# Two norms as two fused VectorE instructions a block, and new tables for the middle and last steps

### What is the reference?

```python
x = x + conv(group_norm(x))                     # 3x3, 128 -> 128 channels
t = to_tokens(x)                                # 1024 tokens an image
v = ln(t)
def attn(v):
    q = ring_of_cosines(heads(v) + rx_theta)    # 16 heads of 8
    ctx = softmax(q @ q.T / sqrt(8)) @ q
    x1 = ln(v + ctx @ w_comb.T + b_comb) * g1 + beta1          # the first norm
    z = cos(x1[..., :8]) * cos(ry_theta)
    f = relu(z @ w1.T + b1) @ w2.T + b2
    return ln(x1 + f) * g2 + beta2                             # the second norm
t = t + attn(v)
t = t + top_2_of_8_experts(ln(t))               # the third norm
```

### What was edited?

The first and second norm get gain and offset on VectorE. `centre_half` computes (source - mean) * gain in one instruction a block and needs no power; `x1_half` computes centred * rstd + offset, and `x2_half` centred * rstd + tokens, in another. GpSimd's passes `scale_x1`, `bias_x1` and `add_x2` go; it keeps the powers, the shift of the angles, the residual biases and the mixing of experts. The feature angles of the middle steps get one more small multiplication. The tables of the middle and last steps are laid anew; in `FIRST_PARTS` only `centre_1` is added. The tables not shown below change in the same manner as `FINISH_PARTS`.

```diff
@@ -105,22 +105,22 @@
 
 
 JOBS = in_order(
-    in_pieces("finish", "project", 1, (25, 4), (26, 4), (27, 4), (28, 4)),
-    in_pieces("conv", "conv", 0, (4, 4), (5, 3), (6, 3), (7, 3), (8, 4), (9, 3), (10, 7)),
-    in_pieces("finish", "project", 0, (17, 4), (18, 5), (19, 3), (20, 4)),
+    at_groups("finish", "expert_bias", (46, 0, 0), (49, 1, 0)),
+    in_pieces("finish", "project", 0, (17, 6), (18, 2), (19, 5), (20, 3)),
     at_groups("finish", "hidden", (13, 0, 0), (14, 0, 1), (15, 0, 2), (16, 0, 3)),
-    at_groups("finish", "turn_gates", (45, 0, 0)),
+    experts_at(43, 44, 47, 48, 50, 53, 54, 55, 56, 57, 58, 59, 60, 61, 62, 63),
     at_groups("finish", "hidden", (21, 1, 0), (22, 1, 1), (23, 1, 2), (24, 1, 3)),
-    in_pieces("finish", "combine", 1, (2, 4)),
-    in_pieces("conv", "conv", 1, (29, 3), (30, 4), (31, 5), (32, 4), (33, 4), (34, 4), (35, 3)),
-    at_groups("finish", "turn_tokens", (36, 0, 0), (37, 1, 0)),
+    in_pieces("conv", "conv", 1, (29, 5), (30, 2), (31, 3), (32, 6), (33, 4), (34, 4), (35, 3)),
+    in_pieces("finish", "combine", 1, (2, 3), (3, 1)),
     at_groups("finish", "route", (38, 0, 0)),
-    at_groups("conv", "tokens", (39, 0, 0), (41, 1, 0)),
     at_groups("keys", "key", (40, 0, 0), (42, 1, 0)),
     at_groups("finish", "features", (12, 0, 0)),
-    at_groups("finish", "expert_bias", (46, 0, 0), (49, 1, 0)),
-    experts_at(43, 44, 47, 48, 50, 53, 54, 55, 56, 57, 58, 59, 60, 61, 62, 63),
-    in_pieces("attend", "combine", 0, (51, 2), (52, 2)))
+    at_groups("finish", "turn_gates", (45, 0, 0)),
+    in_pieces("attend", "combine", 0, (51, 2), (52, 2)),
+    at_groups("finish", "turn_tokens", (36, 0, 0), (37, 1, 0)),
+    in_pieces("conv", "conv", 0, (4, 3), (5, 3), (6, 4), (7, 4), (8, 7), (10, 4), (11, 2)),
+    at_groups("conv", "tokens", (39, 0, 0), (41, 1, 0)),
+    in_pieces("finish", "project", 1, (25, 5), (26, 5), (27, 2), (28, 4)))
 
 FIRST_JOBS = in_order(
     at_groups("attend", "place", (5, 0, 1), (7, 1, 1), (20, 2, 0), (21, 3, 0), (31, 2, 1), (33, 3, 1)),
@@ -133,9 +133,9 @@
     at_groups("second", "tokens", (9, 2, 0), (23, 3, 0)),
     at_groups("conv", "tokens", (44, 0, 0), (57, 1, 0)))
 
-TOGETHER = (4, 6, 8, 10, 17, 19, 25, 27, 29, 34, 51)
+TOGETHER = (4, 8, 10, 17, 26, 32, 34)
 FIRST_TOGETHER = (12, 14, 16, 18, 34, 36, 38, 40, 48, 50, 52, 54, 58)
-LAST_TOGETHER = (1, 32)
+LAST_TOGETHER = (48,)
 
 
 
@@ -143,25 +143,25 @@
 
 
 LAST_JOBS = in_order(
-    in_pieces("finish", "combine", 1, (2, 4)),
-    in_pieces("half0", "project", 0, (46, 6), (47, 10)),
-    at_groups("finish", "hidden", (15, 1, 0), (16, 1, 1), (17, 1, 2), (18, 1, 3)),
     at_groups("finish", "turn_gates", (36, 0, 0)),
-    at_groups("half0", "features", (41, 0, 0)),
-    in_pieces("finish", "project", 1, (19, 8), (20, 8)),
     at_groups("finish", "turn_tokens", (26, 0, 0), (28, 1, 0)),
+    at_groups("finish", "hidden", (16, 1, 0), (17, 1, 1), (18, 1, 2), (19, 1, 3)),
+    at_groups("half0", "route", (55, 0, 0)),
     at_groups("finish", "route", (29, 0, 0)),
     in_pieces("half0", "combine", 0, (33, 4)),
-    experts_at(35, 37, 39, 40, 48, 49, 50, 51, 52, 56, 57, 59),
-    in_pieces("finish", "project", 0, (13, 7), (14, 9)),
-    at_groups("finish", "expert_bias", (42, 0, 0), (54, 1, 0)),
+    in_pieces("half0", "project", 0, (46, 16)),
     at_groups("half0", "turn_tokens", (53, 0, 0)),
+    at_groups("half0", "features", (41, 0, 0)),
+    at_groups("finish", "hidden", (11, 0, 0), (12, 0, 1), (12, 0, 2), (13, 0, 3)),
+    at_groups("finish", "features", (10, 0, 0)),
+    at_groups("finish", "expert_bias", (44, 0, 0), (54, 1, 0)),
+    at_groups("half0", "turn_gates", (60, 0, 0)),
     at_groups("half0", "hidden", (42, 0, 0), (43, 0, 1), (44, 0, 2), (45, 0, 3)),
-    at_groups("finish", "features", (9, 0, 0)),
-    at_groups("half0", "route", (55, 0, 0)),
-    at_groups("half0", "turn_gates", (60, 0, 0)),
-    at_groups("half0", "expert_bias", (62, 0, 0)),
-    at_groups("finish", "hidden", (10, 0, 0), (11, 0, 1), (11, 0, 2), (12, 0, 3)))
+    in_pieces("finish", "project", 1, (20, 12), (21, 4)),
+    at_groups("half0", "expert_bias", (61, 0, 0)),
+    in_pieces("finish", "project", 0, (14, 6), (15, 10)),
+    experts_at(35, 37, 39, 40, 47, 49, 50, 51, 52, 56, 57, 59),
+    in_pieces("finish", "combine", 1, (2, 1), (3, 3)))
 
 
 PRODUCTS = ("late60", "late61", "attended0", "attended1", "late70", "late71", "e00", "e01", "e10", "e11", "e20", "features",
...
 FINISH_PARTS = {
     "context": (0,),
-    "moments_half_1": (3,),
+    "moments_half_1": (4,),
+    "centre_half_1": (4,),
     "normalise_half_1": (5,),
     "cosines": (5, 7, 7, 7),
     "stack": (9,),
-    "moments_2": (21, 22, 29),
-    "normalise_2": (27, 33),
-    "moments_3": (28, 28, 34),
-    "normalise_3": (32, 36),
-    "split_half": (37, 52),
+    "moments_2": (21, 21, 31),
+    "centre_2": (25, 33),
+    "normalise_2": (26, 33),
+    "moments_3": (26, 27, 34),
+    "normalise_3": (33, 34),
+    "split_half": (38, 53),
     "rank": (39, 40, 41),
     "weigh": (42,),
     "gates": (43,),
     "exponentials": (44,),
-    "turn_image": (61, 4),
+    "turn_image": (58, 7),
 }
...
@@ -1447,26 +1454,6 @@
                 nc.gpsimd.tensor_tensor(group_rstd[:, 1:2], group_rstd[:, 0:1], minus_half[:, 0:1],
                                         ALU.pow).then_inc(group_rstd_ready, 1)
 
-            def scale_x1(at, half):
-
-                part = of(at).normed1[:, blocks_of(half), :]
-                pool.wait_ge(normed1_ready, 2 * at + (half + 1))
-                nc.gpsimd.tensor_tensor(part, part, everywhere(gain1), ALU.mult).then_inc(x1_scaled, 1)
-
-            def bias_x1(at, half):
-
-                part = of(at).normed1[:, blocks_of(half), :]
-                pool.wait_ge(x1_scaled, 2 * at + (half + 1))
-                nc.gpsimd.tensor_tensor(of(at).x1_bias[:, blocks_of(half), :], part, everywhere(offset1_bias),
-                                        ALU.add).then_inc(x1_bias_ready, 1)
-
-            def add_x2(at, phase, half):
-                part = normed2[:, blocks_of(half), :]
-                pool.wait_ge(normed2_ready, 2 * at + (half + 1))
-                link(nc.gpsimd.tensor_tensor(part, part, everywhere(gain2), ALU.mult))
-                nc.gpsimd.tensor_tensor(x2[:, blocks_of(half), :], part, tokens[phase][:, blocks_of(half), :],
-                                        ALU.add).then_inc(x2_ready, 1)
-
             def mix(at, stages, base, where, blk):
 
                 tiles = of(at)
@@ -1510,13 +1497,9 @@
                     pool.wait_ge(halves_ready, SECOND)
                     bias_residuals(0, 0, 0)
                     bias_residuals(0, 0, 1)
-                finish_phase, keyed_phase = ((phase + OFFSET[stage]) % UNROLL for stage in ("finish", "keys"))
+                keyed_phase = (phase + OFFSET["keys"]) % UNROLL
                 if "finish" in stages:
-                    scale_x1(finish, 0)
-                    bias_x1(finish, 0)
                     layer_rstd(1, finish, 1)
-                    scale_x1(finish, 1)
-                    bias_x1(finish, 1)
                 if "keys" in stages:
                     if "finish" in stages:
                         pool.wait_ge(feature_ready, finish + 1)
@@ -1527,16 +1510,12 @@
                     bias_residuals(keyed, keyed_phase, 1)
                 if "finish" in stages:
                     layer_rstd(2, finish, 0)
-                    add_x2(finish, finish_phase, 0)
                     layer_rstd(2, finish, 1)
                     layer_rstd(3, finish, 0)
-                    add_x2(finish, finish_phase, 1)
                     layer_rstd(3, finish, 1)
                 if "half0" in stages:
 
                     layer_rstd(1, LAST, 0)
-                    scale_x1(LAST, 0)
-                    bias_x1(LAST, 0)
                 if "finish" in stages:
                     mix(finish, stages, base, where, 0)
                 if "conv" in stages:
@@ -1715,13 +1694,30 @@
                                                    rstd[:, layer, blk:blk + 1], ALU.subtract, ALU.mult)
                 return last
 
-            def add_x2(at, blocks):
-
-                part = of(at).normed2[:, blocks, :]
-                by_block = gain2[:, :].unsqueeze(1).broadcast_to([128, blocks.stop - blocks.start, C])
-                link(nc.vector.tensor_tensor(part, part, by_block, ALU.mult))
-                nc.vector.tensor_tensor(of(at).x2[:, blocks, :], part, tokens[at % UNROLL][:, blocks, :],
-                                        ALU.add).then_inc(x2_ready, 1)
+            def centre_half(layer, at, half, source, target, gain, quarters=range(4)):
+
+                dve.wait_ge(stats_ready[layer], 2 * at + (half + 1))
+                for blk in range(4 * half + quarters.start, 4 * half + quarters.stop):
+                    last = nc.vector.scalar_tensor_tensor(target[:, blk, :], source[:, blk, :], token_stats[:, layer, blk, 0:1],
```

(112 more changed lines are left out.)

### Where does the old version spend its time?

The page is one execution under the profiler, slowest core; times in us unless marked ns, Lnnn a source line. Parts: engine busy times, 40 slices in busy tenths (PEclk is TensorE's granted clock), DMA queues, the critical chain, the costliest instruction groups (busy, mean ns, idle before and its releaser), DMA issues.

```text
span 579.1 us, 15102 instructions; the slowest of 8 cores (577.9 to 579.1 us)
## 1 busy us (share of the span) xinstructions
PE 538.6 (93%) x6374; PEld 187.7 (32%) x6374; DVE 408.3 (70%) x1100; ACT 508.6 (88%) x604; POOL 186.2 (32%) x234
## 2 busy tenths in 40 slices
PE   8998997999889999999998998999989889989998
PEld 3432221322223333323222432232214322422575
DVE  4786948968885876776765877655755478486786
ACT  2159999999999998999999999999998899889752
POOL 5110102034046014126865024048710412454140
PEclk9999999999999999999999999999999999999999
DMA  4410010004320000033021000240210000000021
GB/s 133 104 36 2 2 37 1 1 8 129 126 75 1 1 3 1 1 108 113 26 71 17 2 3 0 75 130 18 87 25 2 2 2 1 2 1 1 8 40 40
DMA packets 23556, 20.77 MB, mean 36 GB/s; under 512 B 13808, under 2 KB 16056, under 8 KB 23488
## 3 DMA queue, kind: packets, MB, share of 16 engines
q1 hardware_dynamic: 22480, 19.29, 11.5%
q10 hardware_dynamic: 1008, 0.51, 0.4%
HBM read 11.34 MB, written 8.39 MB: 34 GB/s over the span
## 4 chain that ended last, share of the span: by engine, by line
PE 54%; ACT 29%; DVE 12%; POOL 3%; issue 1%; DMA 1%; SPq 0%; DVEq 0%
ACT probs L1301 28%; PE sums_acc L890 21%; PE bank L903 9%; PE scores L869 8%; PE bank L782 7%; PE scores L903 3%; DVE block_stats L1703 1%; PE scores L782 1%; PE sums_acc L903 1%; DMA ident<-in_identity 1%; POOL rstd L1440 1%; DVE context L1714 1%; PE scores L763 1%; DVE normed L1714 1%; PE bank L939 1%
## 5 line engine op out<-in xcount | busy, mean ns | idle before, releaser
L1301 ACT ACTIVATE probs<-scores 128x1024 f32<-128x1024 f32 x512 | 479.7, 1059 | 22.7 <-PE scores L869 21.0
L890 PE MATMUL sums_acc<-probs,values 128*32 128x512 f32 x2048 | 264.9, 603 | 2.2 <-DVE sums L1952 1.9
L869 PE MATMUL scores<-keys_queries 32*128 32x512 f16 x1024 | 101.2, 384 | 25.2 <-ACT probs L1301 23.6
L869 PEld LDWEIGHTS scores<-keys_queries 32*128 32x128 f16 x1024 | 26.0, 91 | 158.9 <-ACT probs L1301 129.6
L890 PEld LDWEIGHTS sums_acc<-probs,values 128*32 128x32 f32 x2048 | 44.3, 108 | 75.3 <-issue 63.0
L1438 POOL TENSOR_TENSOR variance<-token_stats,eps 128x4 f32<-128x4 f32 (+1 forms) x33 | 10.3, 311 | 156.4 <-DVE token_stats L1706 148.6
L1476 POOL TENSOR_TENSOR hidden<-hidden 128x512 f32<-128x512 f32 x22 | 28.7, 1303 | 68.8 <-DVE x L2047 47.9
L2051 DVE TENSOR_TENSOR hidden<-bank,gates_unscaled 128x512 f32<-128x512 f32 x44 | 30.3, 688 | 22.4 <-PE bank L903 22.2
L782 PE MATMUL bank<-padded,w_conv 128*128 128x512 f16 x162 | 39.7, 384 | 0.0
L903 PE MATMUL bank<-w_expert,normed 128*32 128x512 f16 x540 | 37.4, 379 | 1.6 <-DVE hidden L2051 1.6
L1440 POOL TENSOR_TENSOR rstd<-variance,minus_half 128x4 f32<-128x4 f32 (+1 forms) x33 | 32.4, 981 | 2.6
(11 more groups left out here) (372 smaller groups left out, 654.7 us busy)
## 6 DMA issues: line engine op xcount, KB each, us to landing
key_rows<-turned SPq DMA_DIRECT2D x12, 256.0 KB
query_rows<-turned SPq DMA_DIRECT2D x12, 256.0 KB
keys_queries<-key_rows SPq DMA_DIRECT2D x12, 256.0 KB
keys_queries<-query_rows SPq DMA_DIRECT2D x12, 256.0 KB
image<-in_x SPq DMA_DIRECT2D x3, 512.0 KB, 3.6
out_image<-image_out SPq DMA_DIRECT2D x32, 32.0 KB, 1.9
sums<-in_conv_w SPq DMA_DIRECT2D x1, 576.0 KB, 6.1
image<-in_x SPq DMA_DIRECT2D x2, 256.0 KB, 3.3
```

Source lines behind the costliest of these rows:

```text
L869: last = nc.tensor.matmul(scores[pair % 3][:, head % 2 * HALF:(head % 2 + 1) * HALF], keys[rows, quad, 128 * blk:128 * (blk + 1)], queries ...
L890: last = nc.tensor.matmul(sums_acc[STRIP * head:STRIP * (head + 1), :], values[:, blk, 8 * (quad // 2) + 2 * head + quad % 2, :], probs[:, ...
L1301: nc.scalar.activation(probs[:, at % RING, :], scores[at % 3][:, :], ACT.Exp, scale=SCORE_SCALE).then_inc(probs_ready, 1)
```

### How fast was the old version?

| what | before |
|---|---|
| time, median of 3 runs | 582.22 us (580.94 to 582.33) |
| the profiled execution's own time | 580.99 us |
| its span, slowest core (all: 577.9 to 579.1) | 579.1 us |
| TensorE matmul busy | 538.6 us (93%) |
| ScalarE busy | 508.6 us (88%) |
| VectorE busy | 408.3 us (70%) |
| GpSimd busy | 186.2 us (32%) |
| granted TensorE clock | 1.0 on every core |
| chain that ended last, by engine | TensorE 54%, ScalarE 29%, VectorE 12%, GpSimd 3% |

### What was expected?

The prediction took the kernel as a race between ScalarE and TensorE, with ScalarE's 21.0 us of waiting for scores as the ceiling of the gain. It summed 582.2 - 3 = 579.2 us, range 575.0 to 583.6.

### Faster or slower?

Change in run time: +0.27%.

| what | before | after |
|---|---|---|
| median, 14 runs of each | 582.3 us | 583.68 us |
| ratio after to before | | 1.0027, 95% interval 1.0018 to 1.0036 |
| the profiled execution's own time | 580.99 us | 584.22 us |
| its span, slowest core | 579.1 us | 582.4 us |
| spans of the other cores | 577.9 to 578.6 | 578.9 to 582.1 |

What follows compares the result with a forecast made beforehand.

Steps and rivals of the forecast that it cites:

- VectorE has room for it: Over the whole span VectorE gets about 16.5 us more, some 4 us per step of about 125 us, and has room.
- the 96 instructions: Fused VectorE instructions replacing 48 old normalisations (17.0 us) in three images of sixteen blocks; 349 ns each, 33.5 us.
- About 3 us out of 21.0: Better spacing of TensorE's unchanged work wins back about 3 us of the 21.0 us that ScalarE waits for scores.
- GpSimd's latency on the second norm: Second norm: nearly 3 us less latency a half, almost hidden at 340 to 360 us (ScalarE busy 19.10 of 20).
- two stretches of the third: 440 to 460 us (ScalarE busy 16.90 of 20) and 500 to 520 us (16.13): losses only TensorE's spacing can win back.
- The rival that the forecast named: Shared bank emptied late by VectorE: 0.6 us in each of four steps, 1 us in the last, 585.6 us; slower 0.21.

### Why was the prediction wrong?

The forecast was 579.2 us, 3 us faster, in a range of 575.0 to 583.6. Measured were 583.68 against 582.3 us, slower with a ratio of 1.0027 (1.0018 to 1.0036).

The main cause is the end of the first attention step. The second instruction of the first norm, four times on VectorE, 1.14 us, stands there ahead of the save of the attention sums, which TensorE needs to go on. On the slowest core TensorE's idle time grew from 0.81 to 1.99 us, and after it the granted clock fell to its lower level, 1.2 GHz, on seven of eight cores in the profiled execution. With these four instructions put behind the save, and nothing else changed, the kernel took 580.78 us, 0.9995 of the kernel before (0.9981 to 1.0008), with every clock at 1.000 in the profiled execution and no such dip in any run compared. With a delay of that size put into the kernel before, it took 584.57 us, 1.0052 of it. With eight products of zeros in the wait, which left VectorE's save as late as it was, no core had the dip and the time was 581.61 us, 1.0008 of the kernel before.

**"VectorE has room for it": the step that failed.** The extra work was sized rightly (33.5 us forecast for the 96 instructions, 32.6 us measured), and VectorE is busy for 72% of the span. But an average says nothing of the instruction that follows. At this boundary 1.14 us of VectorE turned into 1.2 us more idle time on TensorE. The forecast looked at the middle and last tables, which the diff changes much, and not at the first one, which changes by one line: its entry for the second instruction stayed where the old normalisation had been, though it now means GpSimd's part too. The new code with the old tables, in an arrangement that was not tuned, shows the same at the shared bank: four centrings of 3.00 us in all stood there ahead of its emptying, TensorE waited 1.74 us, and the kernel took 589.9 us, 5.0 us more on cores at full clock than with the new tables.

**The clock was not in the sum.** The page before showed full clock throughout, and the forecast took that as given. After, in the runs compared, 72 of 104 core spans have a clock below 0.999. By means over these core spans the wait alone costs a core 1.0 us (579.1 us at full clock, against 578.1 us with the four instructions behind the save), and the fallen clock 1.3 us more (580.4 us). The rest of the change is worth 0.3 us of gain (578.1 against 578.4 us before), so a core with the dip is 2.0 us slower, 580.4 against 578.4 us.

**Eight cores, and the slowest counts.** The median time rose by 1.4 us, less than these 2.0 us. Likely that is because the slowest core was disturbed by something else in many runs, more of them before than after. In the session of the experiments, 10 of 20 runs of the kernel before had two neighbouring cores at 0.995 (one run had four) and took 581.9 to 582.7 us, the others 580.4 to 580.9 us. In the session of the result 11 of 13 runs before took 582.1 to 582.7 us, the other two 580.7 and 580.9 us; after, 8 of 13 had a core at 0.995 or lower, and the other five took 582.2 to 583.2 us, again about 2 us more than the undisturbed ones before.

**"About 3 us out of 21.0": mis-sized, by the runs 0.3 us.** That time is won and lost where ScalarE waits for scores held at the boundary too: on core 5 it waited 2.16 us for them there after, and not at all before. Core 3, whose clock held in both profiled executions, gives the steps apart. The windows after run from the start of one save at a step's end to the next (busy PE, PEld, DVE, ACT, POOL in order):

```profile
162.90:289.30 126.40, 123.23 (x1416) 40.13 (x1420) 93.09 (x237) 119.11 (x129) 37.95 (x51) 1.00 0.11 34
289.30:410.70 121.40, 116.28 (x1388) 36.66 (x1384) 85.64 (x211) 119.40 (x131) 38.96 (x51) 1.00 0.15 41
410.70:537.20 126.50, 114.50 (x1471) 37.67 (x1467) 83.16 (x249) 116.45 (x128) 30.91 (x46) 1.00 0.05 12
```

Before, the same three took 125.2, 122.0 and 127.6 us. So 0.6 and 1.1 us were won in the second and third of them, and the first of the three, which comes behind the boundary, gave back 1.2 us. That little was to be had from GpSimd's latency on the second norm fits the 0.6 us of the second, in which the forecast had looked at it. The forecast had placed the gain in two stretches of the third. At 440 to 460 us nothing was won: between 432 and 460 us ScalarE on core 3 waited 4.4 us for scores before and 4.5 us after. At 500 to 520 us about 1 us was, 4.7 us of waits ending between 495 and 521 us before and 3.7 us after. There the longest wait of TensorE in the attention steps of before, for the bank, is gone (TensorE's timeline before, core 3):

```profile
512.99 0.83 PE L903 MATMUL bank<-w_expert,normed 128*32 128x512 f16 x12 [1.59 <-DVE hidden L2051]
```

The 1.2 us that the first of the three gave back are no matter of the boundary itself, as with the four instructions put behind the save it took 126.4 us too. Nearly all of them are two waits in its last quarter, where ScalarE had none before. ScalarE's timeline before, then after, core 3:

```profile
249.11 43.92 ACT L1301 ACTIVATE probs<-scores 128x1024 f32<-128x1024 f32 x46
```


```profile
256.68 20.52 ACT L1308 ACTIVATE probs<-scores 128x1024 f32<-128x1024 f32 x22
277.83 1.94 ACT L1308 ACTIVATE probs<-scores 128x1024 f32<-128x1024 f32 x2 [0.63 <-PE scores L876]
280.40 9.82 ACT L1308 ACTIVATE probs<-scores 128x1024 f32<-128x1024 f32 x10 [0.63 <-PE scores L876]
```

Just ahead of each, an expert product stood for 0.4 us waiting for VectorE to empty the bank. The second time, that work of VectorE came behind the centring of the image in attention, 1.40 us:

```profile
276.51 1.40 DVE L1701 SCALAR_TENSOR_TENSOR normed<-attended,token_stats,gain 128x128 f32<-128x128 f32 x4
...
278.46 0.69 DVE L2050 TENSOR_TENSOR hidden<-bank,gates_unscaled 128x512 f32<-128x512 f32 x1
```

The first time it came behind two normalisations for the third norm that took 1.73 us. This is read from the trace; which of these instructions makes the waits was not tried.

**The other side.** The rival that the forecast named was of the right kind, VectorE late and in order, but put at the shared bank in every step, 0.6 us each and 585.6 us in all. The large loss was one place, at the accumulator of the sums, and the fallen clock made 1.3 us of it beside 1.0 us of the wait. The range ended at 583.6 us, just below the measured time.

### What carries over to other kernels?

Work moved to an engine with room is to be looked up in that engine's queue at each point where the critical engine waits for it: the price is set by what stands ahead of that one instruction, also in tables that the diff hardly touches. A wait of TensorE has a second price, the products behind it at half the clock; in these runs the clock held after idle times of 0.8 to 1.6 us, fell on two of eight cores after 1.74 us and on four to seven of eight after 2.0 us. What cost nothing here was to put the other engine's work behind the release rather than ahead of it. With eight cores under one time, compare spans and clocks core by core, since a dip on two cores can hide or feign a third of a per cent.

### What did the runs show of the hardware?

**After the same wait the clock falls on some cores and holds on others.** In the changed kernel core 3 had the same idle time of 1.99 us as core 5 and kept a clock of 1.00, while core 5 had 0.57 from 164 to 168 us. Shorter waits lost it less often. The kernel before has a wait of 1.58 or 1.59 us between 510 and 514 us on every core, and the clock was 1.00 on all eight afterwards. The new code with the old tables has one of 1.73 to 1.75 us between 277 and 282 us, after which six cores stayed at 1.00 and two fell. Core 2 and core 4 of it, windows after that wait:

```profile
282.00:286.00 4.00, 4.00 (x52) 1.02 (x50) 2.68 (x6) 3.83 (x4) 2.87 (x5) 1.00 0.00 0
```

```profile
282.00:286.00 4.00, 4.00 (x36) 0.94 (x28) 2.50 (x4) 1.94 (x2) 2.55 (x4) 0.59 0.00 0
```

These are waits at different places, with other work around them, so the length alone is not shown to decide. The Trainium skill, "TensorE: Matmul & The Clock Gate", section "What's actually happening", has the clock throttled by default and released by activity, with two levels of 1.2 and 2.4 GHz, by a monitor whose window is "free-running" and does not start with the kernel. The traces agree as far as they go: in the same program the clock falls after the same wait on some cores and not on others, and with eight products of zeros in the wait it held on all eight.

**A third level, on pairs of cores.** In the profile after, cores 4 and 5, and no others, ran from about 566 us to the end at a lower clock; the windows of core 5:

```profile
560.00:566.00 6.00, 5.41 (x144) 3.65 (x136) 4.06 (x15) 2.46 (x7) 0.71 (x2) 1.00 0.27 55
566.00:582.00 16.00, 13.59 (x321) 9.20 (x310) 9.07 (x29) 4.20 (x14) 0.00 (x0) 0.83 0.11 36
```

In steps of 2 us the records show 0.81 there from 568 us on. In runs of the kernel before, two neighbours at 0.995 had spans of 579.8 to 580.9 us against 578.4 us. The same page, section "Seeing it yourself", tells of a peak-current limit at 13/16 of the clock, which is 0.81, for a whole die. The level agrees; the reach does not, as the other two cores of the die stayed at 1.00 until their products ended, and the measurement decides. That the cores at 0.995 in other runs have this same level is likely and was not seen in a trace. The change does not clearly make it more frequent: 22 of 160 core spans before were at 0.995, 17 of 104 after at 0.995 or lower.

**VectorE's fused instruction can take four times as long beside GpSimd.** The second instruction of the first norm was 347 ns at the median and 1,399 ns at most. The timeline after, core 3, VectorE and then GpSimd:

```profile
282.66 1.66 DVE L1709 SCALAR_TENSOR_TENSOR x_bias<-normed,rstd,offset_bias 128x128 f32<-128x128 f32 x2
```

```profile
282.89 1.28 POOL L1463 TENSOR_TENSOR hidden<-hidden 128x512 f32<-128x512 f32 x1 [0.44 <-DVE hidden L2050]
```

Two instructions take 1.66 us and end 0.15 us behind GpSimd's pass of 1.28 us. The Trainium skill, "SBUF — State Buffer", section "Who interferes with whom", says that a VectorE instruction with two inputs in SBUF contends with a GpSimd instruction that reads SBUF; the trace agrees. So taking passes from GpSimd also made VectorE faster in places: the context multiplication after the first boundary, with both inputs in SBUF, took 1.40 us before, beside a GpSimd pass of 1.28 us, and 0.43 us after, when GpSimd had no pass to do there (core 5, before and after):

```profile
163.85 1.40 DVE L1961 TENSOR_TENSOR context<-sums,weight_inv 128x256 f32<-128x256 f32 x1
```

```profile
164.35 0.43 DVE L1960 TENSOR_TENSOR context<-sums,weight_inv 128x256 f32<-128x256 f32 x1
```
